# Layer 1's routing logits as extra columns of attention's products, rows normed by ScalarE, bias sums on TensorE

## The edit

- Before attention (`prepare_logits`), TensorE multiplies the output weights by the routing weights `wr1`, which gives four more columns of the output weights (`wfx`), and makes the two sums that take mean and bias into account.
- In attention's loop, each image's projection gets one more product (two matmuls of four columns) with the normed text tile as the stationary side; six such products for the image tiles come in the last image. The output product is 260 columns wide, not 256. VectorE copies four columns out of each of the two.
- The logits are then put together by VectorE from these parts. The transposes, copies and products of `pe_route` and `act_dispatch` are gone.
- ScalarE, not VectorE, norms the rows that are stored for the gather.
- The sum over the experts' bias outputs is a run of 96 + 4 matmuls on TensorE (`biases_sum`), not six operations on GpSimd.
- The largest weight is taken expert by expert: two of them near the end of attention's loop, two after the slots are known; the scale product of TensorE stands ahead of the experts' first transposes.
- The stores of `h` and of the normed rows are cut into two and three.

```diff
     def project(b, slot):
         for bank, w_, done in ((0, wq, q_psum), (1, wk, k_psum)):
...
+            if bank == 0:
+                for k in range(KC):
+                    ins = nc.tensor.matmul(PS[:, 0, BASE_AT:BASE_AT + E1], xTb[:, slot, k, IMG:SEQ], wr1[:, k, :],
+                                           start=(k == 0), stop=(k == KC - 1))
             ins.then_inc(done, 1)
...
     def out_text(b, slot):
-            ins = nc.tensor.matmul(PS[:, 6, 0:D], oTb[:, m, :], wf[:, m, :], start=(m == 0), stop=(m == KC - 1))
+            ins = nc.tensor.matmul(PS[:, 6, 0:PAY1], oTb[:, m, :], wfx[:, m, :], start=(m == 0), stop=(m == KC - 1))
...
     def rope(b):                                   # VectorE
             dve.wait_ge(done, b + 1)
+            if bank == 0:
+                nc.vector.tensor_copy(base1[:, :, bass.ds(b, 1)], PS[:, 0, BASE_AT:BASE_AT + E1].unsqueeze(2))
...
     def add_text(b):
+        nc.vector.tensor_copy(part1[:, :, bass.ds(b, 1)], PS[:, 6, D:PAY1].unsqueeze(2))
         nc.vector.tensor_tensor(hb, PS[:, 6, 0:D].unsqueeze(1), hb, ALU.add).then_inc(h3_added, 1)
...
     def batch(b, slot):
+        if known(b, BATCH - 1):
+            dve.wait_ge(w_high, len(BY_ACT) + 8)
+            top_of_expert(0)
         if not known(b, 0):
             add_text(b - 1)
+        if known(b, BATCH - 1):
+            logit_base()
+            top_of_expert(1)
...
-    def act_layer1(act, roots):
+    def act_layer1(act, roots, normal):
         roots()
-        act_dispatch(act, (NF + BATCH, 0), x2G, 1)
+        act.wait_ge(scales_ready, 7)
+        def norm_row(t):
+            normal(pay1[:, t, 0:D], h[:, t, :], t, P).then_inc(pay_normed, 1)
+        for t in range(6):
+            norm_row(t)
         act.wait_ge(logits_ready, 3)
         nc.scalar.activation(rb[:, 0, :], rb[:, 1, :], ACT.Exp).then_inc(sig_ready, 1)
...
     def pe_layer1(pe):
         biases_out(0)
-        pe_route(pe, (NF + BATCH, 0), x2G, pay1, wr1, 4, 1)
-        pe_scale(pe, 1)
+        pe.wait_ge(h3_added, NT)
         biases_out(2)
         pe_count(pe, 1)
+        biases_sum()
         pe_slots(pe, 1, TOPK * NT, SLOT1, inrow1, intile1)
         pe.wait_ge(slots_ready, 2)
         pe.wait_ge(dest_ready, 2)
+        pe.wait_ge(rest_ready, 1)
+        pe_scale(pe, 1)
         pe_experts1(pe)
...
-    def dve_layer1(dve, chain, inverse_roots):
-        moments_of_all(dve, chain, 2)
-        inverse_roots()
-        dve_norm(dve, pay1)
-        dve.wait_ge(stage_free, AHEAD + W1W // CW)
-        dve_bound(dve, chain, w1h.rearrange("p (e n) -> p e n", e=E1)[:, :, 0:KC * F1], add_bias)
-        dve_scale(dve, chain, 1)
-        dve.wait_ge(route_psum, NT)
+    def dve_layer1(dve, chain, scales):
+        for t in range(BATCH, NT):
+            ins = nc.vector.bn_aggr(mv[:, t, :], stats[:, t, 0, :])
+        scales(0, NT, off_mean)
+        chain.link(nc.vector.tensor_tensor(lg, raw1, over(rstd, E1), ALU.mult))
+        nc.vector.tensor_tensor(lg, lg, over_experts(c_br), ALU.add).then_inc(logits_ready, 1)
...
         positions(dve, chain, TOPK, SLOT1, 1, inrow1, intile1, 2)
-        dve.wait_ge(rest_ready, 6)
-        dve_experts1(dve)
+        dve.wait_ge(c_copied, 1)
+        for i, bank in enumerate(C_BANKS):
+            ins = nc.vector.tensor_tensor(rest1[:, 2 * i:2 * i + 2, :], csum.unsqueeze(1).broadcast_to([P, 2, D]),
+                                          PS[:, bank, :].rearrange("p (e n) -> p e n", e=2), ALU.subtract)
+        ins.then_inc(rest_ready, 1)
+        dve.wait_ge(w_high, len(BY_ACT) + W1W // CW)
+        for e in (2, 3):
+            ins = top_of_expert(e)
+        dve_bound(dve, chain, tops[:, 0:E1], add_bias)
+        dve_experts1(dve, chain)
```

More of the change, by code:

```diff
@@ L72 @@
 SAT = 17.0
+BASE_AT = KC * SEQ
 def ceil_even(n):
@@ L299, in build @@
         gbh, gbl = rl.take([(F1 // P) * E1], F16), rl.take([(F1 // P) * E1], F16)
+        wfx = rl.take([KC, PAY1])
+        sums1, bfT = rl.take([2 * E1]), rl.take([KC])
         XE = XW - W1W // 2 - 2 * E1 * D
@@ L331, in build @@
         assert early.at <= rg.at
-        x2G = rg.take([2, KC, P])
         csum = rg.take([D])
+        wfT = tcos.rearrange("p i k s -> p (i k s)")[:, 0:KC * D].rearrange("p (k n) -> p k n", k=KC)
+        base1, part1, raw1 = rc[:, 0:4, :], rc[:, 4:8, :], rc[:, 8:12, :]
         w0x = X[:, :].bitcast(F16)
@@ L397, in build @@
         w_high = sem("w_high")
-        x2_copied = sem("x2_copied")
         stats_ready = sem("stats_ready")
-        route_psum = sem("route_psum")
+        image_base = sem("image_base")
         logits_ready = sem("logits_ready")
@@ L512, in store_out @@
             sp.wait_ge(out_written, 16 * (1 + PER))
[L515 to L542, removed]
         def pe_count(pe, done):
@@ L559, in pe_slots, with over_experts @@
             ins.then_inc(map_psum, 1)
[L561 to L573, removed]
         def over(ap, n):
             return ap.unsqueeze(1).broadcast_to([P, n, NT])
+        def over_experts(ap):
+            return ap.unsqueeze(2).broadcast_to([P, E1, NT])
         def over_tiles(ap):
@@ L690, in top_of, with top_of_expert @@
             return nc.vector.tensor_reduce(tops[:, e:e + 1], both, AXS[1], ALU.max, apply_absolute_value=True)
+        def top_of_expert(e):
+            return nc.vector.tensor_reduce(tops[:, e:e + 1], w1h[:, e * W1N:e * W1N + KC * F1], AX, ALU.max,
+                                           apply_absolute_value=True)
         def dve_bound(dve, chain, weights, bound):
-            chain.link(nc.vector.tensor_reduce(amax[:, 0:1], weights, AXS[len(weights.shape) - 2], ALU.max,
+            chain.link(nc.vector.tensor_reduce(amax[:, 0:1], weights, AX, ALU.max,
                                                apply_absolute_value=True))
@@ L700, in dve_scale @@
             top, scale_, un = amax[:, 2:3], hscale[:, 2 * layer:2 * layer + 1], hscale[:, 2 * layer + 1:2 * layer + 2]
-            chain.link(nc.vector.tensor_reduce(top, PS[:, 5 - 2 * layer, 0:P], AX, ALU.max))
+            chain.link(nc.vector.tensor_reduce(top, PS[:, 5 + layer, 0:P], AX, ALU.max))
             if layer == 0:
@@ L713, in pe_scale @@
             pe.wait_ge(amax_ready, layer + 1)
-            nc.tensor.matmul(PS[:, 5 - 2 * layer, 0:P], amax[:, 0:1].broadcast_to([P, P]), k_ident, start=True, stop=True)\
+            nc.tensor.matmul(PS[:, 5 + layer, 0:P], amax[:, 0:1].broadcast_to([P, P]), k_ident, start=True, stop=True)\
                 .then_inc(amax_psum, 1)
@@ L1010, in act_experts1, with dve_experts1 @@
             copy_y(PAIRS1 - 1, (PAIRS1 - 1) % 2, (PAIRS1 - 1) // 2)
-        def dve_experts1(dve):
+        def dve_experts1(dve, chain):
             def split_x(i, slot, j, e):
@@ L1050, in tile @@
                     split_x(0, 0, 0, expert_of(0))
+                    dve_scale(dve, chain, 1)
                 if not known(i, PAIRS1 - 1):
@@ L1060, in pool_slots1 @@
         def pool_slots1(pool):
-            pool.wait_ge(rows_stored, 64)
+            pool.wait_ge(rows_stored, 96)
             pool.wait_ge(source_ready, 2)
@@ L1074, in send @@
                 if i == 0:
-                    pool.wait_ge(sum_based, 48)
+                    pool.wait_ge(sum_based, 64)
                     pool.wait_ge(dest_ready, 2)
@@ L1100, in sp_rest @@
             sp.dma_start(wattn_sb, wattn).then_inc(attn_loaded, 16)
+            sp.dma_start(wfx[:, :, 0:D], wattn[:, 3 * KC * D:4 * KC * D].rearrange("p (k n) -> p k n", k=KC))\
+                .then_inc(attn_loaded, 16)
             sp.dma_start(rowsF.rearrange("p a n -> p (a n)"), rows_f.broadcast_to([P, 2 * D])).then_inc(attn_loaded, 16)
@@ L1125, in act_rest @@
             act_attention(act, roots)
-            act_layer1(act, roots)
+            act_layer1(act, roots, normal)
         def pe_rest(pe):
@@ L1184, in dve_rest @@
             dve_attention(dve, chain, inverse_roots)
-            dve_layer1(dve, chain, inverse_roots)
+            dve_layer1(dve, chain, scales)
         NF = 0
@@ L1264, in values @@
             def values(b, slot):
+                if known(b, 0):
+                    pe.wait_ge(prep_copied, 3)
                 pe.wait_ge(pt_copied, b + 1)
@@ L1277, in out_text, with prepare_logits, base_images @@
                 for m in range(KC):
-                    ins = nc.tensor.matmul(PS[:, 6, 0:D], oTb[:, m, :], wf[:, m, :], start=(m == 0), stop=(m == KC - 1))
+                    ins = nc.tensor.matmul(PS[:, 6, 0:PAY1], oTb[:, m, :], wfx[:, m, :], start=(m == 0), stop=(m == KC - 1))
                 ins.then_inc(pr_psum, 1)
+            def prepare_logits():
+                pe.wait_ge(attn_loaded, 48)
+                pe.wait_ge(small1_loaded, 16)
+                for c in range(KC):
+                    for m in range(KC):
+                        nc.tensor.transpose(PS[:, 3, (c * KC + m) * P:(c * KC + m + 1) * P], wf[:, m, c * P:(c + 1) * P],
+                                            k_ident)
+                for c in range(KC):
```

(140 more changed lines are left out.)

## The computation

```python
h = h + _L1_attn_ref(_layernorm(h), Wq, bq, Wk, bk, Wv, bv, Wf, bf)   # ends in: return out @ Wf.T + bf
h = h + _L1_ffn_ref(_layernorm(h), w1, b1, w2, b2, wr, br)

def _L1_ffn_ref(x, w1, b1, w2, b2, wr, br):        # 4 experts, 256 -> 1024 -> 256, the best 2 of each row
    logits = xf @ wr + br
    topk_vals, topk_idx = jax.lax.top_k(logits, K)
    gates = jax.nn.softmax(topk_vals, axis=-1)
    h = jax.nn.gelu(jnp.einsum('nd,edh->enh', xf, w1) + b1[:, None, :], approximate=False)
    y = jnp.einsum('enh,ehd->end', h, w2) + b2[:, None, :]
    c = jnp.einsum('eh,ehd->ed', jax.nn.gelu(b1, approximate=False), w2) + b2
    c_sum = c.sum(axis=0)
    ...
    out = jnp.einsum('nk,nkd->nd', gates, y_sel - c_sel + c_sum[None, None, :])
```

## Baseline

| what | before |
|---|---|
| time, median of 3 runs (lowest, highest) | 913.93 us (911.53, 914.46) |
| the profiled execution: its time, its span | 913.15 us, 911.0 us |
| busy in the span: TensorE, VectorE, ScalarE, GpSimd | 779.7, 529.8, 363.2, 375.5 us |
| 420 to 520 us (attention's loop): TensorE busy, clock | 100.00 us of 100, 1.00 |
| length of one image in that loop, from one score product to the next | 8.8 us |
| 553 to 581 us (norms and routing): TensorE busy, clock | 27.75 us of 28, 0.68 |
| 592 to 627 us (slots of the rows): TensorE busy, clock; VectorE busy | 7.00 us of 35, 0.58; 25.72 us |
| 627 to 860 us (experts of layer 1): TensorE busy, clock | 233.00 us of 233, 0.99 |

### One profiled run, no edit

One profiled execution on the slowest core, in us unless ns is written; L12 is line 12 of the kernel. 1 busy time (PEld: TensorE's weight loads), 2 busy tenths in 40 slices (PEclk: granted clock), 3 DMA queues, 4 the chain that ended last, 5 costly groups with the idle time before them and its releaser, 6 DMA issues.

```text
span 911.0 us, 17558 instructions
## 1 busy us (share of the span) xinstructions
PE 779.7 (86%) x5422; PEld 612.3 (67%) x5423; DVE 529.8 (58%) x1266; ACT 363.2 (40%) x792; POOL 375.5 (41%) x320
## 2 busy tenths in 40 slices
PE   4898806999999998398999979916999999999992
PEld 3677603666666665266777758815989989899881
DVE  5898888333333333476787847693545555445550
ACT  5795662333333333243444432202444333443430
POOL 3369911232232322244555530033355555555432
PEclk9998956999999999788999977657999999999997
DMA  9930241321212111601121203031133332333325
GB/s 280 421 154 1 93 154 33 100 35 23 35 24 33 29 29 19 201 24 48 46 69 47 69 23 128 19 110 42 37 46 49 50 52 46 50 51 48 42 25 143
DMA packets 36722, 66.72 MB, mean 73 GB/s; under 512 B 3488, under 2 KB 28944, under 8 KB 34992
## 3 DMA queue, kind: packets, MB, share of 16 engines
q1 hardware_dynamic: 22672, 46.90, 15.5%
q0 software_dynamic: 13824, 19.01, 13.2%
q10 hardware_dynamic: 192, 0.38, 0.1%
HBM read 45.23 MB, written 23.74 MB: 76 GB/s over the span
## 4 chain that ended last, share of the span: by engine, by line
PE 76%; DVE 8%; POOL 5%; issue 5%; ACT 2%; DMA 2%; SPq 0%; POOLq 0%; DVEq 0%; ACTq 0%
PE PS L930 14%; PE PS L738 14%; PE PS L943 14%; PE PS L756 7%; PE PS L1236 4%; POOL X L1719 4%; PE PS L1242 3%; PE PS L1251 2%; PE PS L746 2%; PE PS L1278 2%; PE PS L1578 1%; PE PS L530 1%; PE PS L1268 1%; PE PS L916 1%; PE PS L1270 1%
## 5 line engine op out<-in xcount | busy, mean ns | idle before, releaser
L1081 POOL DMA_INDIRECT sum<-X,dest x48 | 97.4, 2029 | 107.5 <-ACT X L997 95.4
L738 PE MATMUL PS<-X,Y 128*128 x576 | 134.3, 384 | 1.2 <-DVE Y L836 1.2
L943 PE MATMUL PS<-X 128*128 x768 | 133.5, 273 | 1.8 <-ACT X L997 1.8
L930 PE MATMUL PS<-X 128*128 128x256 f16 x768 | 130.7, 276 | 1.6 <-DVE X L1015 1.6
L987 ACT ACTIVATE X<-PS,X 128x256 f32<-128x256 f32 x192 | 75.4, 475 | 110.5 <-PE PS L930 110.5
L930 PE MATMUL PS<-X,Y 128*128 128x256 f16 x384 | 105.7, 275 | 0.0
L943 PE MATMUL PS<-Y,X 128*128 x384 | 104.7, 273 | 0.0
L847 DVE SCALAR_TENSOR_TENSOR Y<-PS,Y 128x512 f32<-128x512 f32 x48 | 36.0, 751 | 111.4 <-PE PS L738 111.4
L902 POOL DMA_INDIRECT sum<-Y,dest x24 | 38.1, 1586 | 148.0 <-ACT Y L813 148.0
L738 PEld LDWEIGHTS PS<-X,Y 128*128 128x128 f16 x576 | 56.9, 99 | 60.8 <-issue 4.3
L930 PEld LDWEIGHTS PS<-X 128*128 x768 | 75.8, 99 | 11.5 <-issue 2.2
(11 more groups left out here) (327 smaller groups left out, 1541.8 us busy)
## 6 DMA issues: line engine op xcount, KB each, us to landing
X<-in_w_dram SPq DMA_DIRECT2D x11, 1024.0 KB, 17.4
stage<-in_w_dram SPq DMA_DIRECT2D x16, 512.0 KB, 3.5
xs<-Y SPq DMA_DIRECT2D x1, 2860.0 KB, 10.2
sum<-h SPq DMA_DIRECT2D x1, 2816.0 KB, 9.8
xs<-Y SPq DMA_DIRECT2D x2, 1032.0 KB, 6.2
h<-in_txt_dram SPq DMA_DIRECT2D x2, 1024.0 KB, 17.1
sum<-h SPq DMA_DIRECT2D x1, 2048.0 KB, 7.5
Y<-in_patches_dram SPq DMA_DIRECT2D x3, 672.0 KB, 8.0
```

The lines of the kernel that those rows point to most:

```text
L738: ins = nc.tensor.matmul(PS[:, 2 * u + s, 0:F0], x_[:, slot, k, :], w_[:, at_:at_ + F0], start=(n == 0), stop=(n == 3 * KC - 1))
L930: ins = nc.tensor.matmul(PS[:, 2 * s + c // 2, (c % 2) * T1:(c % 2 + 1) * T1], part[:, off:off + P], x_[:, slot, k, :], start=(n == 0), st ...
L943: ins = nc.tensor.matmul(PS[:, 4 + a, 0:D], h_[:, s, c, a * P:(a + 1) * P], part[:, off:off + D], start=(s == 0 and c == 0 and n == 0), st ...
L1081: nc.gpsimd.indirect_dma_start(out=sum1, out_offset=bass.IndirectOffsetOnAxis(ap=dest[:, i:i + 1], axis=0), in_=y1buf[:, i // 2 % 2, i % 2 ...
```

## Measured

Faster: a run takes 2.6% less time than it did.

The changed kernel took 890.01 us (median of 4 runs, 888.51 to 891.11) against 913.71 us (911.53 to 914.46, 4 runs) for the kernel before: a ratio of 0.9742, with a 95% interval of 0.9726 to 0.9759, or 23.7 us less. The profiled execution, the slowest of the four, has a span of 889.3 us against 911.0 us, so the two traces differ by 21.7 us. In the table each point is the start of the operation named, or its end where the row says so.

What follows compares the result with a forecast made beforehand. VectorE was taken to bound the stretch between attention and experts, TensorE attention's loop. 25 + 6 + 1 - 2 - 5.5 = 24.5 us, about 24 with the image tiles' copies, so 889.5 us; 8 times in 10 between 881 and 898 us.

Steps and rivals of the forecast that it cites:

- this path: VectorE between attention's last image tile and the logits: some 3.8 us would remain, taking 25 us off.
- The reduction of 8.7 us: VectorE between attention and the experts: the 8.68 us reduction leaves the path with norms, transposes and routing products, within 25 us.
- The quiet GpSimd: Behind the choices, 591.6 to 600.7: six GpSimd operations beside slow VectorE operations go away, 6 us less.
- The bias sum on TensorE: Behind the choices: about 16 us for 96 matmuls, about as long as VectorE's slots, costing nothing or a little.
- The loop of attention: TensorE is full there; small products with VectorE's copy cost 0.35 us for each of 16 images, 5 to 6 us.
- the way to a slower kernel: Attention's loop: small products let TensorE's clock fall; 3 us more per image, about 932 us; slower by over 0.3%: 0.03.
- The start of the experts: After the slots: 6.3 us of VectorE work against 5.87 us idleness, scale product before first transposes; 2 us later.
- The higher clock in the slot products: TensorE's slot products before the experts: a higher clock may save 1 us.
- the last half microsecond of its sum: The image tiles' copies: half a microsecond given back, taking the gain from 24.5 to about 24 us.

## Afterwards

### Why the prediction was right

**The main cause.** The kernel is 23.7 us faster mainly because layer 1's routing logits are no longer made in a pass of their own. Before, 22 tiles were normed by VectorE, transposed and multiplied by TensorE after the last tile of attention, and the logits stood 28.7 us behind the moments (554.06 to 582.78); with their parts made inside attention they stand 2.8 us behind (562.37 to 565.13). The prediction took 3.8 us for this path and 25 us for the gain; the traces give 26.0 us. With the routing pass kept and only the bias sum and the maxima changed, the kernel took 906.65 us, not 890.01 us. So the logits as columns, with the norms on ScalarE that they allow and the stores cut up, are worth 16.6 us after what they cost attention. What the cut stores give by themselves was not measured.

**The reduction of 8.7 us** over the weights of all experts was counted as leaving the path with the rest. Alone it was not worth that: taken out of the stretch while the routing pass stayed, it brought the logits only 1.3 us sooner, as VectorE then waited 14.15 us for TensorE. Put on VectorE's path in the changed kernel, ahead of the logits, it delayed the choices by its full 8.9 us; since 3.0 us came back at the start of the experts and 1.3 us in the slot products, the kernel took 894.84 us, 4.8 us more. Parts that run side by side leave the path only together.

**The quiet GpSimd.** The prediction took 6 us off the small operations behind the choices, because VectorE's ran slowly beside GpSimd's bias sum. Measured: 6.8 us. With the sum put back on GpSimd in the changed kernel a 128x88 operation went from 0.25 to 2.28 us, and the kernel took 895.25 us. The Trainium skill, "GPSIMD Engine Reference", section "8. Key points", says that GpSimd shares its SBUF interfaces with VectorE, which is contended by instructions with two SBUF inputs or in a two-port mode; by that rule, the trace agrees, for the slow ones here have two inputs from SBUF. Beside the same GpSimd operations a reduction of one input took its 0.20 us, and copies out of PSUM 0.24 and 0.25 us.

**The bias sum on TensorE.** The prediction held about 16 us for it, from a run of such matmuls of which a part was at the lower clock, and little or no cost. It took 12.6 us at the full clock (1.00 granted from 572 to 586 us), TensorE then waited 1.78 us for VectorE, and it cost nothing.

**The loop of attention.** The prediction read TensorE as full there and charged 0.35 us an image, 5 to 6 us, for two products of four columns. An image took 9.27 us, not 8.82 us: the products took the 0.34 us that were counted, and 0.10 us more were lost where they break the run of products around them, a term that was put at nothing. The stage from attention's first moments to the last image tile's took 6.3 us longer in this trace, and 7.0 and 7.3 us longer in those of two other kernels with the same products. With the products left out and VectorE's copies kept, an image took 8.84 us, the stage 0.8 us more than before, and the kernel 882.43 us. TensorE's granted clock was 0.99 from 420 to 520 us; the way to a slower kernel that the prediction named, a clock that falls there, did not occur.

**The start of the experts** is a term that was mis-sized: 2 us were predicted, 3.0 us measured. The prediction set 6.3 us of new VectorE work against the 5.87 us that VectorE had been idle. The work was sized rightly (6.4 us from the destinations to the end of the last operation on the maxima), but the last 1.8 us of that idle time were the transposes and a copy, which still have to follow. What counts is when the transposes start. Before, they waited for the gathered rows and started 4.2 us behind the destinations; now VectorE's 6.4 us, 0.2 us and TensorE's scale product come first, at the lower clock (0.50 granted from 590 to 604 us) with 0.67 us, and they start 7.25 us behind. With no maxima taken there the first split came 6.0 us behind the destinations, as before, not 9.0 us.

**The higher clock in the slot products**, for which the prediction took 1 us, did not help: that step failed. These products are two halves of 22 matmuls, which took 2.82 us each in the kernel before. In the changed kernel the first half, which nobody waits for, took 1.94 us (0.78 granted); the second half, which VectorE waits for, took 2.82 us as before (0.50 granted). With all maxima on VectorE's path both halves took 1.55 us.

Together: 26.0 + 6.8 - 6.3 - 3.0 = 23.5 us, and 0.6 us less in and behind the experts, against 23.7 us between the medians. The prediction had about 24 us. Its 889.5 us is 24.4 us below the 913.9 us it started from, so the last half microsecond of its sum was named but hardly taken off. The logits and the small operations gave 1.0 and 0.8 us more than predicted, and the loop, the start of the experts and the clock were taken 0.3, 1.0 and 1.0 us too kindly. That these nearly cancelled, so that the total came within 0.5 us, is luck.

### What to carry to other kernels

A linear product with few columns on the result of a larger one can be multiplied into the larger one's weights ahead of time: here four extra columns of a 256-column product cost 0.01 us, while four columns as matmuls of their own cost 0.34 us plus 0.10 us for breaking a run. Before crediting the removal of a long operation, ask what runs beside it: 8.7 us of reduction were worth 1.3 us next to a slower engine, and the same reduction delayed the choices by 8.9 us once that engine's work was gone. Before setting new work against an engine's idle time, take off what must still follow the work within that time: 5.87 us of idleness left room for about 4 us. When VectorE's small operations vary nearly tenfold in the same shape (0.25 and 2.38 us), look at GpSimd in the same microseconds.

### What the runs showed of the hardware

- In the chain of waits a float32 matmul of four columns took 0.17 us (0.34 us for two), one of 165 columns about 0.31 us (2.44 us for eight), one of 256 columns 0.46 us (1.85 us for four). So with 41 times fewer columns than 165 more than half of the price stayed. The Trainium skill, "TensorE: Matmul & The Clock Gate", section "LDWEIGHTS (loading the stationary operand)", has the load take the time of its own columns, at 1.2 to the nanosecond, whatever the number of rows; the four loads of 128 columns would be 0.43 us by it, an estimate. The trace has 0.55 us for these four loads (from 458.34 us), and 0.14 us for one load of 128 float32 columns alone (462.0 us), where the estimate is 0.11 us; the measurement decides. That the loads set the price of the narrow products was not tested.
- The same 22 slot products ran at either level of the granted clock, in a way that was not forecast. After the same bias sum the last 22 took 2.82 us in the changed kernel, 1.65 us with the routing pass kept, and 1.55 us with the maxima on the path. Around the first 22, TensorE had been idle for 1.78 and 1.06 us in the changed kernel, for 1.76 and 0.18 us with the routing pass kept, and for 0.42 and 1.45 us with the maxima on the path. What decides between the two levels (1.2 and 2.4 GHz) here stays open; it was worth about 1.2 us of VectorE's wait (2.00 us against 0.82 and 0.72 us).
- VectorE's operation on 2 elements in the softmax took 1.47 us in the loop (458.24 us) beside GpSimd's 2.13 us operation, and ended 0.02 us after it; with GpSimd quiet it took 0.17 us (396.13 us). It has one tensor as input, so having two is not the only way to be slow there. This stands in both kernels, in the shadow of TensorE, which is busy for 100 of 100 us in the loop.
